# Folding the spectrum of an inverse DFT and writing each output tile from four column quarters

## The edit

For output tiles of four image rows, the transform matrix's entry for frequency row h + 16 is that for h times 1 on even output rows, and times -1 on odd ones. Tiles j and j + 4 of the spectrum are 16 rows apart, so their sum serves the even rows of an output tile and their difference the odd ones. VectorE makes both after the last spectrum tile (the sums into the room of `XL`, the differences in place), and TensorE waits for these. A tile's matmuls are then 4 contraction steps instead of 8, for the real and the imaginary part, each written as four matmuls of 32 output columns, one for each image row; they go to four partition quarters of the same bank. The matrix blocks are loaded as before, all of them, also those of the upper four spectrum tiles.

```diff
+        XL_flat = XL.rearrange("p b t c -> p (b t c)")
+        folded = [[XL_flat[:, r * (N // 2) * 4:(r + 1) * (N // 2) * 4].rearrange("p (j n) -> p j n", j=T // 2) for r in range(2)],
+                  [F_[:, 0:T // 2, :] for F_ in (FR, FI)]]
...
-            pe.wait_ge(c_f, T)
+            pe.wait_ge(c_folded, 2)
             with pe.Fori(0, T // 2) as i2:
                 for s in range(2):
                     i = 2 * i2 + s
                     pe.wait_ge(c_dft[s], 16 * (T // 2 + i2 + 1))
                     pe.wait_ge(c_x, i + 1)
-                    for r, spectrum in enumerate((FR, FI)):
-                        for j in range(T):
-                            mm = nc.tensor.matmul(bank(4 + s), dft[:, s, r, j, :], spectrum[:, j, :],
-                                                  start=(r == 0 and j == 0), stop=(r == 1 and j == T - 1))
+                    for r in range(2):
+                        for j in range(T // 2):
+                            for row in range(P // WW):
+                                mm = nc.tensor.matmul(bank(4 + s)[row * WW:(row + 1) * WW],
+                                                      dft[:, s, r, j, row * WW:(row + 1) * WW], folded[row % 2][r][:, j, :],
+                                                      start=(r == 0 and j == 0), stop=(r == 1 and j == T // 2 - 1))
                     mm.then_inc(c_pass, 1)
...
             mix(T - 1, False)
+            wait_alone(dve, c_f, T)
+            wait_alone(dve, c_xj, T + 1)
+            for r, F_ in enumerate((FR, FI)):
+                V.tensor_tensor(folded[0][r], F_[:, 0:T // 2, :], F_[:, T // 2:, :], ALU.add)
+                V.tensor_tensor(folded[1][r], F_[:, 0:T // 2, :], F_[:, T // 2:, :], ALU.subtract).then_inc(c_folded, 1)
```

More of the change, by code:

```diff
@@ L278, in build @@
                                                        sem("c_gri"), sem("c_xused"))
-        c_f, c_x = sem("c_f"), sem("c_x")
+        c_f, c_x, c_folded = sem("c_f"), sem("c_x"), sem("c_folded")
         c_link, r_link = sem("c_link"), sem("r_link")
```

## The program it belongs to

```python
x_f = jnp.fft.fft2(x, axes=(1, 2))
a = gate_a * A_f[None]
b = gate_b * B_f[None] * x_f
def step(h, _):
    return (a * h + b, None)
h_final_f, _ = lax.scan(step, jnp.zeros_like(b), None, length=8)
h_final = jnp.fft.ifft2(h_final_f, axes=(1, 2)).real
x = x + h_final
```

## The kernel as it stood

| | |
|---|---|
| time, median of 3 runs | 2890.22 us (2888.91 to 2895.27) |
| profiled execution, its own time | 2893.1 us |
| its span | 2891.3 us |
| mean granted TensorE clock | 0.868 |
| TensorE matmuls busy | 2105.1 us (73%) |
| VectorE busy | 1959.8 us (68%) |
| ScalarE busy | 848.8 us (29%) |
| GpSimd busy | 1402.0 us (48%) |
| inverse matmuls (L556), 256 records | 111.6 us busy |
| their share of the chain that ended last | 4% |

### One profiled run, no edit

How to read it: one execution, slowest core, us unless ns; L and a number is a source line. 1 busy time by engine, 2 the same in 40 slices (tenths; PEclk the granted TensorE clock), 3 DMA queues, 4 the chain that set the end, 5 groups by cost and what they waited for, 6 DMA issues and landing times.

```text
span 2891.3 us, 60053 instructions
## 1 busy us (share of the span) xinstructions
PE 2105.1 (73%) x16418; PEld 1524.3 (53%) x16418; DVE 1959.8 (68%) x3387; ACT 848.8 (29%) x1308; POOL 1402.0 (48%) x1322
## 2 busy tenths in 40 slices
PE   3755597356858885888588858885888598858857
PEld 2433243255546654665466546564656466646745
DVE  6999705644577767766776687668766876687635
ACT  1333103200423332334233323432333143323122
POOL 0000003056655665666566656664666566645563
PEclk9877798667989997999799979997999798979968
DMA  5100110122232223222222232223222322232211
GB/s 115 44 29 29 34 73 4 73 53 55 58 100 58 62 58 100 64 62 58 97 64 60 60 98 61 61 63 96 58 63 72 92 56 61 58 100 51 61 49 26
DMA packets 148272, 183.23 MB, mean 63 GB/s; under 512 B 46573, under 2 KB 116635, under 8 KB 145677
## 3 DMA queue, kind: packets, MB, share of 16 engines
q0 software_dynamic: 42176, 85.49, 12.4%
q1 hardware_dynamic: 96320, 88.68, 9.5%
q10 hardware_dynamic: 9278, 3.84, 0.7%
HBM read 141.97 MB, written 35.92 MB: 62 GB/s over the span
## 4 chain that ended last, share of the span: by engine, by line
PE 33%; DVE 30%; issue 20%; POOLq 6%; POOL 5%; ACT 3%; DMA 2%; DVEq 2%; ACTq 0%; SPq 0%
PE psum L714 6%; PE psum L610 6%; POOL arena L463 5%; PE psum L727 4%; PE psum L594 4%; DVE arena L1416 4%; PE psum L556 4%; PE psum L581 3%; POOLq L476 2%; DVE arena L1387 2%; POOLq L487 2%; PE psum L619 2%; PE psum L697 1%; PE psum L582 1%; DVE arena L1340 1%
## 5 line engine op out<-in xcount | busy, mean ns | idle before, releaser
L463 POOL DMA_INDIRECT arena<-corner_table,arena x1299 | 1378.8, 1061 | 968.3 <-issue 951.6
L714 PE MATMUL psum<-ident,arena 128*128 128x128 f32 x4608 | 638.0, 297 | 228.3 <-DVE arena L1416 217.9
L1416 DVE TENSOR_TENSOR arena<-arena 128x1152 f32<-128x1152 f32 x480 | 624.3, 1354 | 151.3 <-POOLq L448 119.7
L714 PEld LDWEIGHTS psum<-ident,arena 128*128 128x128 f32 x4608 | 570.1, 155 | 283.0 <-issue 280.7
L956 ACT ACTIVATE arena<-psum 128x512 f32<-128x512 f32 x128 | 76.5, 598 | 995.7 <-PE psum L714 995.7
L900 ACT ACTIVATE arena<-psum,biasT,w1scale 128x512 f32<-128x512 f32 x512 | 355.0, 783 | 45.6 <-PE psum L594 44.8
L727 PE MATMUL psum<-arena 128*128 128x128 f16 x4608 | 276.1, 224 | 13.8 <-issue 12.5
L727 PEld LDWEIGHTS psum<-arena 128*128 128x128 f16 x4608 | 273.3, 101 | 16.6 <-issue 16.0
L610 PE MATMUL psum<-arena,w 128*64 128x512 f32 x1024 | 247.9, 605 | 0.0
L432 POOL MEMSET arena<- 128x17280 f32 x1 | 14.5, 14502 | 476.9 <-DVE scaling L1471 476.9
L594 PE MATMUL psum<-XT,w_high 128*128 128x512 f16 x512 | 200.7, 392 | 27.2 <-DVE X L1395 11.9
(11 more groups left out here) (237 smaller groups left out, 2702.6 us busy)
## 6 DMA issues: line engine op xcount, KB each, us to landing
corner_table<-arena SPq DMA_DIRECT2D x64, 512.0 KB
arena<-corner_table SPq DMA_DIRECT2D x512, 64.0 KB
arena<-corner_table,arena POOLq DMA_INDIRECT x1299, 2.7
arena<-c_dft SPq DMA_DIRECT2D x16, 1024.0 KB, 4.8
arena<-L_ffn_W ACTq DMA_DIRECT2D x4, 512.0 KB
out_dram<-X SPq DMA_DIRECT2D x8, 256.0 KB, 3.7
w<-L_ffn_W ACTq DMA_DIRECT2D x2, 512.0 KB
arena<-c_taps SPq DMA_DIRECT2D x1, 392.0 KB
```

Source lines behind the costliest of these rows:

```text
L463: pool.indirect_dma_start(out=ring[:, slot, k, :], out_offset=None, in_=table_rows_of[parity], in_offset=bass.IndirectOffsetOnAxis(ap=ista ...
L714: mm = nc.tensor.matmul(P_TA[g // 4][:, g % 4 * P:(g % 4 + 1) * P], prod[:, slot, k, :], ident[:, :], start=(k == 0), stop=(k == K - 1), i ...
L1416: V.tensor_tensor(prod[:, slot].rearrange("p k (q c) -> p (k q) c", q=4), ring[:, place].rearrange("p k (q c) -> p (k q) c", q=4), weights ...
```

## Measured

The kernel now needs 1.6% less time.

The kernel takes 2841.9 us (median of 4 runs, 2839.5 to 2852.5) against 2890.9 us before: ratio 0.9835, 95% interval [0.9808, 0.9863], so 49 us less. The profiled execution's span went from 2891.3 to 2837.8 us.

What follows compares the result with a forecast made beforehand. TensorE was taken to set the inverse stage's time, all of it on the path: 2890.2 - 54.7 (halved contraction in concurrent quarters) + 9.3 (folds) = 2844.8 us, plus some tenths; predicted 2845 us, range 2838 to 2865 us.

Steps and rivals of the forecast that it cites:

- The folds: Ahead of the inverse stage on VectorE: four folds of 128x2048 f32, about 9.3 us added, fully exposed.
- The matrix loads: In the inverse stage: the next 1024 KB land 4.9 us after issue, inside 6.9 us, so hidden with 2 us to spare.
- the stage's saving: Inverse stage on TensorE: four column quarters work at once, a tile takes 6.9 us, eight tiles save 54.7 us.
- some tenths for a slower start: Added to the 2844.8 us sum: some tenths of a us for a fuller start.

## Afterwards

### Why the prediction was right, and where it was off

**The main cause.** The inverse transform's matmuls, which the rest of the kernel waits for in this stage, take 58.0 us instead of 111.6, because the fold halves the contraction and the four 32-column matmuls that replace each full one run at the same time in the four column quarters of the array. From that 53.6 us the folds (the sums and differences that VectorE makes ahead of the matmuls) take back 9.0. The last output tile is evicted at 407.86 us instead of 452.75, 44.9 us sooner, and the kernel takes 2841.9 us instead of 2890.9. With every full matmul split into four quarters but without the fold, the kernel took 2888.0 us, the same as before: the quarters are what makes the fold possible at no cost, not a gain of their own.

**The folds.** Four sums of 128x2048 f32, predicted as 9.3 us, fully exposed, from sums of half the size that follow each other at 1.15 and 1.25 us (doubled, four of them are 9.2 to 10.0 us). They follow each other at 2.20 us and start TensorE 9.0 us later after the forward loop; with them left out, the stretch from the forward loop's end to the last eviction was 9.1 us shorter. So they were exposed in full, as predicted.

**The matrix loads.** Predicted to stay hidden, since 1 MB lands 4.9 us after its issue and a tile leaves 6.9 us. That is what happened: the loads land after 4.8 us, TensorE waits for none of them, and the evictions stay 6.87 us apart.

**The term that was mis-sized.** The prediction put the stage's saving at 54.7 us, counting all eight tiles at the full clock (its own rounded terms, 8 x (13.7 - 6.9), make 54.4), and allowed some tenths for a slower start. The saving was 53.6. TensorE has idled for over 30 us when the stage begins, and its granted clock is at 1.2 GHz at first, for 3.1 us before the change and for 5.8 us after it. The first tile took 10.1 - 6.87 = 3.2 us longer than the others, where it had been 15.57 - 13.71 = 1.9 us before; so what was allowed as some tenths came to 1.4 us. That is the draw of these two executions and not shown to come from the change: with two halves in the place of four quarters, after an idle time as long, the lower clock lasted 3.7 us and the first tile took 2.1 us longer than the others, 0.3 us more than before the change. Together with folds that cost 0.3 us less than predicted, the stage alone makes 2890.9 - 44.9 = 2846 us, 1 us from the 2845 forecast.

**The remaining 4 us.** The measured saving is 49 us, of which the stage explains 44.9; the 95% interval reaches from 39.6 to 55.5 us, so the difference is within it. So that the total came within 3 us of the forecast is in part luck: the runs scatter by more than that. In the two profiled executions the part behind the stage even differs by 8.6 us. The stores of the finished images (timeline of the SyncE queue) show where; of the kernel before:

```profile
2112.82 0.41 SPq L406 DMA_DIRECT2D out_dram<-X  x1
2399.74 0.41 SPq L406 DMA_DIRECT2D out_dram<-X  x1
2692.65 0.42 SPq L406 DMA_DIRECT2D out_dram<-X  x1
```

and of the kernel after:

```profile
2066.25 0.41 SPq L409 DMA_DIRECT2D out_dram<-X  x1
2356.03 0.41 SPq L409 DMA_DIRECT2D out_dram<-X  x1
2639.25 0.42 SPq L409 DMA_DIRECT2D out_dram<-X  x1
```

The last of these images took 292.9 us before and 283.2 after, with the same instructions; the image ahead of it went the other way, 286.9 us before and 289.8 after. In other executions the long one is another image: with two halves in the place of four quarters one of them took 1221.27 - 927.54 = 293.7 us early in the run, without the folds one took 1783.22 - 1486.61 = 296.6 us in the middle. So the long image moves from trace to trace, and the four runs of the changed kernel alone reach from 2839.5 to 2852.5 us: most likely this belongs to the execution and not to the change.

Most of the 9.7 us lies in one stretch of the image, 21.0 us long before and 13.7 after, with the same work in both traces (window, its length, busy us and instructions of PE, PEld, DVE, ACT and POOL, granted clock, DMA share, GB/s; first of the kernel before, then of the kernel after):

```profile
2425.00:2446.00 21.00, 15.31 (x90) 12.53 (x90) 9.59 (x17) 4.73 (x6) 10.48 (x10) 0.69 0.15 34
2381.30:2395.00 13.70, 11.43 (x97) 9.12 (x96) 9.65 (x17) 4.31 (x6) 5.58 (x5) 1.00 0.14 25
```

Before the change VectorE waited 3.5 us there for a gather that GpSimd issues, and TensorE 3.65 us for VectorE; from 2433.9 to 2445.8 us the granted clock was then at its lower level (0.50). After the change TensorE had no such wait there, and the clock stayed at 1.00. Why that gather came later in one execution stays open.

### What to carry to other kernels

Where an algebraic fold halves the contraction but asks for different moving data in different output rows, the matmul can be split by output columns at no cost (f32, 512 moving columns: 112.0 us in quarters, 111.6 in full width), if the parts go to different quarters of the array and take turns in the instruction stream: the same matmuls ordered quarter after quarter took three times as long, 20.72 us for a tile instead of 6.87. Judge such a fold by full-width steps saved against the exposed elementwise work ahead of it, here 53.6 us against 9.0. Before halving a stage, look whether the loads that feed it still land within the shorter step, here 4.8 us against 6.87. A small load that held up nothing can come to do so: with the folds left out, VectorE waited for one until 354.24 us, and TensorE's third tile began about 0.2 us late.

### What the hardware showed that I had not expected

- TensorE doesn't hold strictly to the order of the stream between quarters. With all matmuls of a quarter together I expected 27.4 us for a tile; it took 20.72, since at each change of quarter two records started together four times in a row, where strict order would allow two such pairs: matmuls of the next quarter started ahead of waiting ones of the last. The reach is about four records (two f32 matmuls); a sharper bound wasn't tried.
- Four concurrent f32 streams of 512 columns each run at the pace of one: the fours of weight loads come every 0.43 us, as single ones do at full width.
- The slow start after idling varies in length and doesn't follow the idle time: at the lower clock TensorE ran for 3.1 us after 33.1 us of idling before the change, 4.1 after 32.5 with quarters but no fold, 5.0 after 33.7 with the folds left out of the changed kernel, 5.8 after 41.3 with the change, 6.0 after 41.1 with its matmuls ordered quarter after quarter, and 3.7 after 42.4 with two halves in the place of four quarters. Each is one trace, so how much of it is chance isn't known; the first tile took 1.9 to 3.2 us longer than the others where that was worked out.
